# Decoder layer on eight cores: edge products ahead of a weight remainder, constants shared between two engines, queries of the first tiles and the first maximum moved

## The diff under test

In the prologue, TensorE's `conv_in(2)` and later ones wait for three of the four steps of `taps`; only the first adding of `edges` (`taps(0)`) waits for GpSimd's edge steps, and GpSimd makes `rest_wx(2)` behind them. The B and C columns of `aux_hi` and `aux_lo` are made in two halves, each awaited by its own product. The constant rows of `sta` are written for pairs 0 to 13 by VectorE and for 14 to 23 by ScalarE in two parts. In the attention, `queries(1)` comes earlier on TensorE and on ScalarE, ScalarE's copy of the last values comes behind `queries(0)`, VectorE takes tile 0's first maximum between the statistics and the aggregates of the variance, and the four `attend` of a tile stand in one row behind `attn_out` of the tile before.

```diff
@@ -68,6 +68,7 @@
 TRIG = 6
 WARM = 16
 X_WARM = 3
+EYE_BY_ACT = (14, 19, 24)
 
 
 HID = 704
@@ -116,7 +117,7 @@
     ctx = ExitStack()
     with ctx:
         names = (
-            "norm_in par_in x_in0 x_in1 x_in2 x_in3 id_in aux_in dtp_in eb_first mask_in eye_in ctx_in tab_in wx_in0 wx_in1 wx_in2 wx_in3 zr_in0 zr_in1 zr_in2 "
+            "norm_in par_in x_in0 x_in1 x_in2 x_in3 id_in aux_in mask_act dtp_in eb_first mask_in eye_in ctx_in tab_in wx_in0 wx_in1 wx_in2 wx_in3 zr_in0 zr_in1 zr_in2 "
             "wo_in0 wo_in1 wo_in2 wo_in3 rows_out ec_out sta_in sta_in2 mov_in0 mov_in1 eb_in0 eb_in1 xw_in fw_in "
             "y_out fill squared mean_sq pow xs xs_act x_tr x_hi x_lo aux_hi aux_lo exps p_dt p_bc bc_sb c_split "
             "p_g g_sb dt_in soft dt cum cum_hl edge dd mask trig_d trig_a ctx_tr ctx_sb ctx_dup p_k krope_t krope_u "
@@ -462,7 +463,7 @@
                 if k == 1:
                     pe.wait_ge(s["bc_sb"], 2)
                 if k >= 2:
-                    pe.wait_ge(s["tap"], TAPS * (k if k >= PRE else k - 1))
+                    pe.wait_ge(s["tap"], TAPS * (k if k >= PRE else k - 1) - 1)
                 parts = []
                 for kt in range(KT):
                     c = slice(kt * P, (kt + 1) * P)
@@ -485,6 +486,7 @@
                     pe.wait_ge(s["decay"], k - 2)
                 if k == BATCH:
                     pe.wait_ge(s["sta_in2"], 16 * 4)
+                    pe.wait_ge(s["mask_act"], 2)
                 if k % BATCH == 0:
                     j = k // BATCH
                     pe.wait_ge(s[f"mov_in{j % 2}"], 16 * 2 * (j // 2 + 1))
@@ -589,8 +591,8 @@
                     last = pe.matmul(bank[2][:, 0:T // 2], lhs[hf], rhs[:, ts], start=i == 0 and hf == 0,
                                      stop=i == len(parts) - 1 and hf == 1)
             last.then_inc(s["p_dt"], 1)
-            pe.wait_ge(s["aux_lo"], 2)
-            for b, lo in ((bank[3], 0), (bank[4], N)):
+            for i, (b, lo) in enumerate(((bank[3], 0), (bank[4], N))):
+                pe.wait_ge(s["aux_lo"], i + 2)
                 parts = []
                 for kt in range(KT):
                     parts += three(aux_hi[:, kt, lo:lo + N], aux_lo[:, kt, lo:lo + N], xh[:, kt], xl[:, kt])
@@ -854,8 +856,8 @@
             r1_to_channels(3)
             q_product(2)
             probs_to_keys(0, 0)
+            queries(1)
             q_product(3)
-            queries(1)
             probs_to_keys(0, 1)
             all_scores(1)
             queries(2)
@@ -873,11 +875,9 @@
                 attn_channels(n - 2)
                 probs_to_keys(n - 1, 2)
                 probs_to_keys(n - 1, 3)
-                attend(n - 1, 0)
-                attend(n - 1, 1)
                 attn_out(n - 2)
-                attend(n - 1, 2)
-                attend(n - 1, 3)
+                for g in range(GROUPS4):
+                    attend(n - 1, g)
             n = TILES - 1
             probs_to_keys(n, 0)
             probs_to_keys(n, 1)
@@ -885,11 +885,9 @@
             x2_to_channels(0)
             probs_to_keys(n, 2)
             probs_to_keys(n, 3)
-            attend(n, 0)
-            attend(n, 1)
             attn_out(n - 1)
-            attend(n, 2)
-            attend(n, 3)
+            for g in range(GROUPS4):
+                attend(n, g)
             pe.wait_ge(s["w_lo"], 2 * KT)
             pe.wait_ge(s["wd_lo"], WD_PIECES)
             gate_up(0)
@@ -948,6 +946,12 @@
             act.dma_start(aux_raw[:], d["aux_w"]).then_inc(s["aux_in"], 16)
             act.dma_start(dtp[:], d["dt_par"]).then_inc(s["dtp_in"], 16)
             act.preload_act_table_set(LN_EXP)
+
+            def constant_rows(i):
+                ks = slice(EYE_BY_ACT[i], EYE_BY_ACT[i + 1])
+                act.activation(sta[0:R_CONST, ks], spread(raw_eye[:], 1, EYE_BY_ACT[i + 1] - EYE_BY_ACT[i]), ACT.Copy
+                               ).then_inc(s["mask_act"], 1)
+
             for t in range(TILES):
                 act.wait_ge(s[f"x_in{t}"], 16)
                 act.activation(squares[:, t], xa[:, t], ACT.Square,
@@ -962,7 +966,8 @@
             act.wait_ge(s["norm_in"], 16)
             for kt in range(KT):
                 act.activation(xh[:, kt], bank[kt], ACT.Copy, scale=norm_c[:, kt:kt + 1]).then_inc(s["x_hi"], 1)
-            act.activation(aux_hi[:, :, 0:2 * N], aux_raw[:, :, 0:2 * N], ACT.Copy).then_inc(s["aux_hi"], 1)
+            for lo in (0, N):
+                act.activation(aux_hi[:, :, lo:lo + N], aux_raw[:, :, lo:lo + N], ACT.Copy).then_inc(s["aux_hi"], 1)
             round_wx(0)
             act.wait_ge(s["dtp_in"], 16)
             act.activation(a_neg[:], dtp[:, 1:2], ACT.Exp).then_inc(s["exps"], 1)
@@ -998,10 +1003,13 @@
                 act.wait_ge(s["p_k"], 2 * (i + 1))
                 act.activation(k_raw[:, 2 * i:2 * i + 2], bank[7 - i].rearrange("p (t d) -> p t d", d=D), ACT.Copy
                                ).then_inc(s["k_raw"], 1)
+            act.wait_ge(s["eye_in"], 16)
+            constant_rows(0)
             for k in range(2, PRE):
                 conv(k)
                 round_wx(k + X_SPLIT - 1)
             round_zh(1)
+            constant_rows(1)
             for k in range(BATCH):
                 decay(k)
 
@@ -1118,15 +1126,15 @@
 
             r1_rows(0)
             values(2)
-            values(3)
             r1_rows(1)
             queries(0)
+            values(3)
             r1_rows(2)
             r1_rows(3)
             probs(0, 0)
             probs(0, 1)
+            queries(1)
             probs_by_key(0, 0)
-            queries(1)
             probs(0, 2)
             probs_by_key(0, 1)
             probs(0, 3)
@@ -1211,7 +1219,7 @@
             dve.tensor_scalar(v[:], bank[2][:, 0:T // 2], dtp[:, 0:1], None, ALU.add).then_inc(s["dt_in"], 1)
 
             dve.wait_ge(s["eye_in"], 16)
-            dve.tensor_copy(sta[0:R_CONST], spread(raw_eye[:], 1, PAIRS)).then_inc(s["mask"], 1)
+            dve.tensor_copy(sta[0:R_CONST, 0:EYE_BY_ACT[0]], spread(raw_eye[:], 1, EYE_BY_ACT[0])).then_inc(s["mask"], 1)
             dve.wait_ge(s["soft"], 3)
             dve.scalar_tensor_tensor(dt[:], v[:], 0.0, dt[:], ALU.max, ALU.add).then_inc(s["dt"], 1)
             dve.wait_ge(s["dt"], 1)
@@ -1255,6 +1263,8 @@
                     dve.scalar_tensor_tensor(a3[:, :, j:S], x3[:, :, 0:S - j], par[:, k, TAPS - 1 - j:TAPS - j],
                                              a3[:, :, j:S], ALU.mult, ALU.add).then_inc(s["tap"], 1)
                 dve.wait_ge(s["tap"], TAPS * k + TAPS - 1)
+                if k == 0:
+                    dve.wait_ge(s["edge"], 9)
                 first = a3[:, :, 0:TAPS - 1]
                 dve.tensor_tensor(first, first, spread(edges[:, k], 1, 2 * TILES), ALU.add).then_inc(s["tap"], 1)
 
@@ -1263,7 +1273,6 @@
                 dve.tensor_tensor(zh[:, k % 2, 1], zr_raw[:, k % Z_RAW], zh[:, k % 2, 0].bitcast(F32),
                                   ALU.subtract).then_inc(s["zh_lo"], 1)
 
-            dve.wait_ge(s["edge"], 9)
             taps(0)
             dve.wait_ge(s["p_g"], 1)
             for i in range(2):
@@ -1341,7 +1350,7 @@
                 dve.scalar_tensor_tensor(r1[:, t], b_o[t // 2][:, (t % 2) * D:(t % 2 + 1) * D], ry[:, t:t + 1], r1[:, t],
                                          ALU.mult, ALU.add).then_inc(s["r1"], 1)
 
-            def variance(src, stats, m, r, n, counter, first, done):
+            def variance(src, stats, m, r, n, counter, first, done, between=None):
 
                 steps[0] = first
 
@@ -1351,6 +1360,8 @@
 
                 for t in range(n):
                     step(dve.bn_stats(stats[:, t], src[:, t]))
+                if between:
+                    between()
                 dve.wait_ge(s[counter], steps[0])
                 for t in range(n):
                     step(dve.bn_aggr(m[:, t, 0:2], stats[:, t]))
@@ -1376,10 +1387,18 @@
             dve.wait_ge(s["rope_u"], 2)
             dve.tensor_tensor(qrt[:, 0], qrt[:, 0], qru[:, 0], ALU.add).then_inc(s["rope"], 1)
             residual(3)
+
+            def maxima(n, g):
+                dve.wait_ge(s["p_s"], GROUPS4 * n + g + 1)
+                if n and g == BY_ACT:
+                    dve.wait_ge(s["ex"], GROUPS4 * (n - 1) + g + 1)
+                dve.tensor_reduce(mx[:, g], bank[g].rearrange("p (h k) -> p h k", k=S), AX.X, ALU.max, negate=True
+                                  ).then_inc(s["mx"], 1)
+
             rest = slice(1, TILES)
             dve.wait_ge(s["r1"], TILES)
-            variance(r1[:, rest], st6[:, rest], mv[:, rest], rl[:, rest], TILES - 1, "ln", 2, "ln_var")
-
+            variance(r1[:, rest], st6[:, rest], mv[:, rest], rl[:, rest], TILES - 1, "ln", 2, "ln_var",
+                     between=lambda: maxima(0, 0))
 
             def less_maxima(n):
 
@@ -1391,11 +1410,8 @@
                                       ALU.add).then_inc(s["sub"], 1)
 
                 for g in range(GROUPS4):
```

(12 more changed lines are left out.)

## What the kernel has to compute

```python
def mixer(x):                       # x: (64 sequences, 64 tokens, 256)
    xn = _rms(x, norm_w)
    z, xc, B, C, dt = split(xn @ in_proj_w.T, [3072, 6144, 6272, 6400])
    xp = concat([conv_state, xc])                       # 3 columns of state ahead
    xc = silu(conv_b + sum(conv_w[:, k] * xp[:, :, k:k + s] for k in range(4)))
    dt = softplus(dt + dt_bias); A = -exp(A_log)
    # per step: h = exp(A * dt) * h + B x ;  y = h C + D x
    y = _rms(y, inner_norm_w) * silu(z)
    return x + y @ out_proj_w.T

def cross_attention(x, ctx):
    q, k, v = rope(x @ Wq), rope(ctx @ Wk), ctx @ Wv
    return softmax(q k^T / sqrt(8)) v @ Wout + bout

def ffn(x):
    return (silu(q_gate(x)) * q_up(x)) through q_down   # int weights, scale per row

x = _layernorm(x + mixer(x))
x = _layernorm(x + cross_attention(x, ctx))
out = _layernorm(x + ffn(x))
```

## Baseline

| | |
|---|---|
| time, median of 3 runs | 263.72 us (262.69 to 264.49) |
| profiled execution | 263.41 us, span of its slowest core 261.5 us |
| spans of the 8 cores | 259.4 to 261.5 us |
| busy of the span: PE, PEld, DVE, ACT, POOL | 94%, 78%, 79%, 61%, 68% |
| granted TensorE clock | 0.996 to 1.000 of full |
| chain that ended last | PE 76%, DVE 8%, ACT 6%, POOL 4%, issue 3%, DMA 3% |

### Profiler output for the unedited kernel

One profiled execution on the slowest core, in us unless ns is written; L12 is line 12 of the kernel. 1 busy time (PEld: TensorE's weight loads), 2 busy tenths in 40 slices (PEclk: granted clock), 3 DMA queues, 4 the chain that ended last, 5 costly groups with the idle time before them and its releaser, 6 DMA issues.

```text
span 261.5 us, 6203 instructions; the slowest of 8 cores (259.4 to 261.5 us)
## 1 busy us (share of the span) xinstructions
PE 247.2 (94%) x2305; PEld 203.1 (78%) x2305; DVE 207.3 (79%) x358; ACT 160.7 (61%) x320; POOL 178.2 (68%) x181
## 2 busy tenths in 40 slices
PE   8797898999999999999999999998998999999993
PEld 8585666788887888888888888776886788899992
DVE  0697988699979886898698988998379889556575
ACT  4665876855785489547955595345326878943440
POOL 3396994599999983999299949995865784301011
PEclk9999999999999999999999999999999999999999
DMA  6932796766745563444333321500000000000002
GB/s 139 272 121 69 131 172 151 171 187 180 189 131 146 145 186 113 128 97 137 91 110 113 99 89 53 133 20 3 0 4 0 3 3 3 4 0 3 1 3 80
DMA packets 19272, 24.03 MB, mean 92 GB/s; under 512 B 3954, under 2 KB 16214, under 8 KB 19242
## 3 DMA queue, kind: packets, MB, share of 16 engines
q1 hardware_dynamic: 18538, 22.94, 34.1%
q10 hardware_dynamic: 704, 0.69, 1.1%
HBM read 22.80 MB, written 0.82 MB: 90 GB/s over the span
## 4 chain that ended last, share of the span: by engine, by line
PE 76%; DVE 8%; ACT 6%; POOL 4%; issue 3%; DMA 3%; SPq 0%; POOLq 0%; ACTq 0%
PE psum L446 35%; PE psum L557 14%; PE psum L536 5%; PE psum L509 3%; PE psum L767 3%; PE psum L818 3%; DMA ident<-k_ident 3%; DVE acc L1255 3%; PE psum L803 2%; PE psum L790 2%; PE psum L836 2%; POOL wx L1528 2%; PE psum L492 1%; PE psum L704 1%; ACT e_sb L934 1%
## 5 line engine op out<-in xcount | busy, mean ns | idle before, releaser
L1255 DVE SCALAR_TENSOR_TENSOR acc<-psum,par,acc 128x504 f32<-128x504 f32 (+2 forms) x72 | 52.8, 733 | 8.9 <-ACT acc L941 5.3
L557 PE MATMUL psum<-wo_raw,yz 128*128 128x256 f32 x192 | 45.6, 380 | 0.0
L557 PEld LDWEIGHTS psum<-wo_raw,yz 128*128 128x128 f32 x192 | 35.8, 190 | 5.0
L446 PE MATMUL psum<-xh,zh 128*128 128x512 f32 x96 | 37.6, 432 | 1.6 <-DVE yz L1308 1.6
L446 PE MATMUL psum<-xh,wx 128*128 128x512 f32 x96 | 35.8, 414 | 1.5 <-DVE acc L1259 1.5
L1552 POOL TENSOR_TENSOR e_sb<-e_sb,gd 128x512 f32<-128x512 f32 x24 | 33.5, 1394 | 1.8
L1528 POOL TENSOR_TENSOR wx<-wx_raw,wx 128x256 fp32r<-128x256 f32 x24 | 20.1, 844 | 21.3 <-ACT wx L919 21.1
L1544 POOL TENSOR_TENSOR gd<-g_sb,dd 128x512 f32<-128x512 f32 x24 | 31.5, 1311 | 0.5
L1615 POOL TENSOR_TENSOR ssq<-ssq,sq 128x512 f32<-128x512 f32 x22 | 30.3, 1378 | 1.5 <-ACT sq L1020 1.5
L1524 POOL TENSOR_TENSOR rl<-rl,mhalf 128x1 f32<-128x1 f32 (+2 forms) x9 | 5.7, 628 | 37.7 <-DVE rl L1358 37.7
L1024 ACT ACTIVATE psum<-psum 128x512 f32<-128x512 f32 x24 | 14.0, 582 | 23.5 <-PE psum L446 23.5
(11 more groups left out here) (198 smaller groups left out, 610.3 us busy)
## 6 DMA issues: line engine op xcount, KB each, us to landing
eb<-ec_rows SPq DMA_DIRECT2D x22, 256.0 KB, 4.5
zr_raw<-zr SPq DMA_DIRECT2D x24, 192.0 KB, 3.8
wx_raw<-wx SPq DMA_DIRECT2D x24, 128.0 KB, 5.0
wo_raw<-wo SPq DMA_DIRECT2D x24, 128.0 KB, 2.4
raw<-f_w SPq DMA_DIRECT2D x4, 352.0 KB, 5.0
raw_d<-f_wd SPq DMA_DIRECT2D x3, 256.0 KB, 3.4
eb<-ec_rows SPq DMA_DIRECT2D x4, 128.0 KB, 5.0
out<-xo SPq DMA_DIRECT2D x4, 128.0 KB, 1.7
```

The costliest lines, as they stand in the source:

```text
L446: last = pe.matmul(into, lhs, rhs, start=i == 0, stop=i == len(parts) - 1)
L557: last = pe.matmul(b_o[t // 2][:, t % 2 * D:(t % 2 + 1) * D], yz[:, k % 2, t * P:(t + 1) * P], wo_raw[:, k % O_RAW], start=k == 0 and t % ...
L1255: dve.scalar_tensor_tensor(a3[:, :, j:S], x3[:, :, 0:S - j], par[:, k, TAPS - 1 - j:TAPS - j], a3[:, :, j:S], ALU.mult, ALU.add).then_inc( ...
```

## Measured

The kernel now needs 0.81% less time.

| | before | after |
|---|---|---|
| median, 12 runs each | 263.81 us | 261.57 us |
| after over before | | 0.9919 (95% interval 0.9897 to 0.9941) |
| spans of the 8 cores in the profiled execution | 259.4 to 261.5 us | 257.2 to 261.3 us |
| mean of those spans | 260.54 us | 258.86 us |

The account below looks back on a forecast made before the run. It took a chain passing from engine to engine to bound the kernel before the pair loop, and TensorE in the loop. Sum: 263.7 - 1.5 + 0.4 = 262.6; it said 262.4 us, range 260.9 to 264.0.

Parts of the forecast that it names:

- The edge products were the link: Prologue: VectorE idles 1.81 us for GpSimd's last edge product; put ahead of the third weight remainder, they end about 1.2 us sooner.
- The softplus chain would come 0.6 us sooner: Prologue: VectorE's copy of the constants shrinks from 2.16 to 1.26 us, so ScalarE's softplus releases the chain about 0.6 us sooner.
- The gain shrinks on ScalarE's copies and on the DMA of the scattered rows: Prologue: two ScalarE copies of about 0.7 us and rows only 0.6 us sooner leave 1.5 of 2.5 us at first decays.
- The third convolution would be bound by the moved remainder: Prologue, TensorE: the third convolution's product starts near 21.2, 2.5 us sooner, then waiting for the moved weight remainder.
- The first tiles' moves cost 0.4 us: Attention start: scores about 0.2 us later behind the fourth value copy, aggregates behind the wait for the maximum; 0.4 us lost.
- The joined attends bring nothing: Attention: putting a tile's attends in one row leaves TensorE's work as it was, 0 us.

## Review

### Why the prediction was right in its time and wrong in three of its terms

The main cause of the outcome: the prologue became 2.1 us shorter (from the first transposes of x to the first transposed and activated tile, `xt`, 20.53 us instead of 22.64 in the mean of the cores), and the loop over the pairs, which runs at TensorE's pace, kept it (156.2 against 156.1 us). With the prologue part alone the kernel took 0.9942 of before (0.9912 to 0.9973), with all of it 0.9919 (0.9897 to 0.9941). The attention's parts cancelled: +0.42 + 0.41 - 0.81 = +0.02 us. The prediction had a gain of 1.5 us in the prologue and a loss of 0.4 us in the attention. They add up to 262.6 us; it said 262.4 us and gave no reason for the 0.2 us between them. Measured were 261.57 us, within its range of 260.9 to 264.0 us.

**The edge products were the link. Right.** VectorE stood idle 1.81 us ahead of its first taps for GpSimd's last edge product. With the edge products moved alone, that idle time is gone, the first taps come 2.36 us sooner and the first `xt` 1.49 us sooner, and the kernel takes 0.9952 of before (0.9923 to 0.9982). That is the largest single part. The forecast had the last edge product 1.2 us sooner; with the whole change it ended 1.63 us sooner.

**The softplus chain would come 0.6 us sooner. Right for what it was reckoned from, too small for the whole.** With only the constants shared and the B and C columns in halves, the running sums of dt are written 8.22 us behind the first transposes instead of 8.85, 0.63 us sooner, on the cores at full clock. With the whole change it is 0.98 us. What came on top belongs to the edge products: moved alone, they bring the running sums 0.49 us sooner, as the third weight remainder of GpSimd no longer runs beside this chain. It shows in durations only (core 2, same sizes before and after): the multiplication ahead of the scan took 0.71 us and then 0.35, the scan 1.11 and then 0.69, but the addition ahead of both 0.41 and then 0.90. And the shortened copy of the constants took 1.50 us, not the 1.26 us of the forecast. The Trainium skill, page "SBUF — State Buffer", section "Who interferes with whom", says that VectorE and GpSimd share one pair of ports under an exclusive lock, which a VectorE copy in a two-port mode, or a VectorE instruction with two inputs in SBUF against a GpSimd instruction that reads SBUF, takes or waits for. The trace agrees: an edge product that takes 0.26 us beside VectorE's taps took 1.12 us beside its 1.26 us copy of the mask, and three weight remainders took 4.02 us beside the 2.16 us copy, 3.17 us beside the 1.51 us one.

**The gain shrinks on ScalarE's copies and on the DMA of the scattered rows. The size came near, the reason failed.** The prediction took 2.5 us at the third convolution down to 1.5 us at the first decays, by two copies of 0.7 us on ScalarE and by scattered rows that come only 0.6 us sooner. Both copies (0.72 and 0.73 us) fell into idle time: before the change ScalarE had waited 2.54 us there, and the first decay still waits for TensorE's differences. The rows were there too: the differences run right behind the product ahead of them. The gain shrank from 2.86 us at the first taps to 2.11 us at the first `xt` for two other reasons. In the mean of the cores the product of the third convolution, which now stands behind the key product on TensorE, comes 2.60 us sooner. The product for z, the mixer's gate, comes next and is 2.20 us sooner, as it now waits for VectorE's remainder of its weights, and that stands behind a last tap which has become long: it adds 24 elements per partition, took 0.18 us before, and takes 1.00 us now, because the moved order puts it beside GpSimd's 1.29 us subtraction for C; both end together, at 22.00 and 21.96 us on core 2. So about 0.4 to 0.5 us of the shrinking is the tap's (an estimate from these starts; the tap is 0.82 us longer, but TensorE was busy for a part of it). That such a tap costs time was seen directly with the edge products moved alone: tap and subtraction then start within 0.02 us of each other, on two cores the tap took 0.18 us, on the six others 1.32 to 1.33 us, and their first `xt` came 0.7 us later.

**The third convolution would be bound by the moved remainder. Wrong.** That remainder was done at 20.71 us and the product started at 21.43 us on the same core, directly behind the key product in TensorE's own order.

**The first tiles' moves cost 0.4 us. Right in kind, half the size.** Ahead of the first scores they cost 0.42 us: the scores wait for all four value copies, and the fourth now stands behind the first query copy. The prediction had 0.2 us for this. The last copy that the scores need does end 0.22 us later (core 2); the other 0.2 us lie between its end and the first score, and no run explains them. Behind the first scores the moves cost 0.41 us: the first maximum starts only 1.1 us after the scores do, and the aggregates of the variance, which the queries of tile 1 need, now wait for it. With the maximum alone put back, this 0.42 us came back (12.97 us instead of 13.39), and the 0.4 us ahead of the scores stayed. With all moves of the first tiles undone, the stages are 0.82 us shorter and the kernel took 260.47 us, 0.9897 of before (0.9863 to 0.9931). By the stages this part made the kernel slower; the intervals of the two ratios overlap.

**The joined attends bring nothing. Wrong; this is the term that was put at nothing without a row to show it.** The same instructions in another order take 0.8 us less over three tiles. Alone they shorten the stage from the scores of tile 2 to the feed-forward layer from 20.13 to 19.32 us. (Its time alone, 0.9979, has an interval of 0.9955 to 1.0003 and would not show it.) Attends, output product, attends took 3.14 us; output product and attends in one row take 2.84 us. This comes three times, and the scores of the last tile, which take 1.43 us instead of 1.26, give 0.17 us back. The Trainium skill, page "TensorEngine Tiling (Array Packing)", section "Key Properties", says that a change of the tiling mode drains TensorE. The trace is in line with it: the attends are products on 128*64, their neighbours on 128*128, and two changes fewer save 0.3 us. That a drain is the mechanism was not tested by itself.

The forecast gain was 1.3 us (1.1 us by its sum) and the measured one is 2.1 us, so the time fell into the range by the range's width and not because all terms were right. By the stages the errors are 0.6 us too little gained in the prologue, 0.4 us too little lost in the first tiles, and 0.8 us left out: 0.6 - 0.4 + 0.8 = 1.0 us. Only the middle one worked against the others.

Left open: why the loop over the pairs varies from core to core, between 155.2 and 156.9 us before and between 155.3 and 158.2 us after. It has a large part in which core of an execution is the slowest, and blurs each of the ratios above.

### What to carry to other kernels

When an engine waits for a row of small operations on GpSimd, look at what stands ahead of them in GpSimd's program: moving them ahead of one large operation took away a wait of 1.8 us. Then read the durations again, not only the waits: an instruction of VectorE that is held by one of GpSimd shows no idle time, only a longer duration. In a stage that TensorE sets, group products of the same shape; and before an order is changed, read which copy the next stage waits for, as moving the one that seems urgent can put the one that is needed behind it.

### What was not expected of the hardware

- A VectorE addition of 24 elements per partition took 0.18 us alone, 1.00 us when started 0.33 us behind a GpSimd subtraction of 1.29 us, and 1.33 us when started with one of 1.30 us: it ends when that one ends. Where both started within 0.02 us of each other, it took 0.18 us on two cores and 1.32 to 1.33 us on six. VectorE's taps, with one input in PSUM, took 0.73 us each whether GpSimd worked beside them or not.
- Two changes fewer between products on 128*64 and on 128*128 saved TensorE 0.30 us in each tile of the attention, 0.15 us per change in the mean.
- The first of four groups of score products releases VectorE only 1.1 us after the first product starts, although all four groups together take 1.46 us; a maximum can't be had sooner by placing it sooner.
